# Splitting all eighteen expert tiles of pairs two to eight, with another opening and another order of loads, in an eight-core attention and expert kernel

## The chip, the cores and the metric

One Trainium2 chip; one program on all 8 cores, with no exchange between them. The metric is the device time of the slowest core, in microseconds (us). Each core has TensorE (PE, with its weight loads as PEld), VectorE (DVE), ScalarE (ACT), GpSimd (POOL) and SyncE (SP, which here only issues transfers).

## The reference

For x of shape 2 x 1024 x 256, the output is x + attention(xn) + experts(xn), where xn is x normalised over its 256 channels:

```
q_latent, kv_latent = xn @ wq_down, xn @ wkv_down            # ranks 192 and 64
q = [q_latent @ wq_nope, rope(q_latent @ wq_rope)]           # 16 heads, 128 + 64
k = [kv_latent @ wk_nope, rope(kv_latent @ wk_rope)]
v = kv_latent @ wv_up
attention = (softmax(causal(q @ k.T) / sqrt(192)) @ v) @ wo
w = softmax over the 8 largest of xn @ gate_w.T              # 32 experts
experts = sum over e of ((silu(xn @ wg[e].T) * (xn @ wu[e].T)) * w[e]) @ wd[e].T
```

## The kernel before, in words

Each core takes one of the two batches and every fourth of its tokens: 256 tokens of its own (QN) against 1024 keys. The 16 heads go in 8 pairs (loop `for p in range(PAIRS)`, p = 0 to 7), and the 32 x 96 rows of the experts in 24 tiles of 128 (IT). Tiles 0, 1, 2 (`BEFORE`) stand in the opening, the others in the pairs as `IN_PAIR` says: 3, 4, 5 in p = 0 as (a, b, c), 6, 7, 8 in p = 1, and so on to 15, 16, 17; then 18 and 19, 20 and 21 (a and c), 22 and 23 (a and b).

All orders are written out by hand: each engine has its own list of calls, and semaphores join them. What matters here:

- **PE** in pair p, with n = p + 1: `scores(p,0)`, `keys(n)`, `project_out(p-1)`, `gate_up(a)`, `scores(p,1)`, `queries_rope(n)`, `scores(p,2)`, the last tile's `down`, `queries_latent(n)`, `scores(p,3)`, `gate_up(b)`, `scores(p,4)`, `down(a)`, two `maxima(n,..)`, `fold_b(p)`, `values(p)`, two maxima, `gate_up(c)`, two maxima, `down(b)`, `add_sums(p)`, `fold_a(n+1)`, `turn_maxima(n)`.
- **A tile's gate and up products** (`gate_up`, L457 to L481) come in two forms. A plain tile multiplies float32 weights with float32 tokens (L480). A tile in `SPLIT` has its weights as a rounded high part `whi` (made by ACT in `weights_high`, L656) and a low part `wlo` (made by POOL in `weights_low`, L1004, which waits for `whi`), and takes three float32r passes (L472 to L474), after a wait for `w_lo`. There are two buffers of each, by `SPLIT_SLOT`.
- **The keys' rope** of the next pair: PE `keys` (L323), DVE `keys_in` (L776: shuffle and cosine product), POOL `rotate_keys` (L1016: per half of 512 keys one sine product and two sums), ACT `keys_hi` (L619).
- **POOL** in pair p: `rotate_keys(p+1)`, `add_probabilities` (L1029), `weights_low` of the next pair's a and b, `rope_weights_low(p+2)` (L1012).
- **ACT** in pair p, after `exponent(p,4)`: `take_fold_b(p)` (waits for PE's `fold_b`), `keys_hi(n,1)`, `rope_weights_hi(n+1)` (L603, waits for the load of `raw_a`), `weights_high` of the next pair's a and b, `half_tanh(c)`, `take_fold_a(n+1)`, `take_maxima(n)`.
- **SP** (L189 to L255) issues in order: the opening's loads, the routing weights to DRAM and back (`spread_routing`, six transfers each), and in each turn of its loop `raw_a` of pair p + 1, three `raw` tiles (each waits for a `down`), a group of routing rows, and `raw_b`.

The opening runs to the first `scores(0,0)`: layer norm, transposes, latents, routing, tiles 0 to 2 and the first pair's queries, keys and maxima.

Of the kernel before, what the change touches and what calls it, by code (L numbers as in the profile page):

```python
# [16 lines left out]
ALU = mybir.AluOpType  # L17
# [15 lines left out]
CH = 512  # L33
# [44 lines left out]
SPLIT = [t for tiles in IN_PAIR[1:] for t in tiles[:2] if t is not None]  # L78
SPLIT_SLOT = {t: slot for tiles in IN_PAIR[1:] for slot, t in enumerate(tiles[:2]) if t is not None}
# [9 lines left out]
def build(nc, d, out):  # L89
    ctx = ExitStack()  # L90
    with ctx:
# [98 lines left out]
        def _(sp):  # L190
# [17 lines left out]
            for t in range(1, SLOTS):  # L208
                sp.dma_start(raw[t][:, :], d["e"][t]).then_inc(w_loaded[t], 16)
            sp.dma_start(raw_a[1][:, :], d["a"][1]).then_inc(a_loaded[1], 16)  # L210
            for s in range(2):
                sp.dma_start(raw_b[s][:, :], d["b"][s]).then_inc(b_loaded[s], 16)
# [24 lines left out]
            for p, tiles in enumerate([BEFORE] + IN_PAIR):  # L237
                if p + 1 < PAIRS and p > 0:
                    sp.wait_ge(fa_ready, p)
                    sp.wait_ge(rope_wlo, p)  # L240
                    sp.dma_start(raw_a[(p + 1) % 2][:, :], d["a"][p + 1]).then_inc(a_loaded[(p + 1) % 2], 16)
                for t in tiles:
                    if t is not None and t + SLOTS < IT:
                        sp.wait_ge(down_done, t + 1)
                        sp.dma_start(raw[t % SLOTS][:, :], d["e"][t + SLOTS]).then_inc(w_loaded[t % SLOTS], 16)
                if p > 0 and p + 1 < len(ROUTED):
                    sp.wait_ge(h_done, ROUTED[p + 1][0] * TPG - (GROUP_SLOTS - 1) * TPG)
                    spread_routing(p + 1)
# [9 lines left out]
        def _(pe):  # L258
# [64 lines left out]
            def keys(n):  # L323

                pe.wait_ge(rope_wlo, n + 1)
                for c in range(2):
# [172 lines left out]
            keep_busy(26)  # L499
            turn(0, ps_s)  # L500
            keep_busy(10)
            pe.wait_ge(wkv_loaded, 16)
            key_latent(0, ps_gu)
            keep_busy(4)
            turn(2, [ps_v[:, k * QN:(k + 1) * QN] for k in range(2)])
            keep_busy(6)
            routing_logits()
            own_products()
            turn(1, ps_s)
            fold_a(0)  # L510
            key_latent(1, ps_s[0])
            gate_up(0)
            keys(0)
            queries_rope(0)
            queries_latent(0)
            turn_routing()
            value_latent()
            gate_up(1)
            gate_up(2)
            keep_busy(6)  # L520
            for u in range(NMAX):
                maxima(0, u)
            fold_a(1)
            turn_maxima(0)
            early = BEFORE[:]
# [53 lines left out]
        def _(act):  # L579
# [39 lines left out]
            def keys_hi(n, c):  # L619
                cols = slice(c * CH, (c + 1) * CH)  # L620
                for e in range(2):
                    act.wait_ge(k_sum, 4 * n + 2 * c + e + 1)
                    nc.scalar.activation(khi[n % 2][HALF[e], e, cols], kf[n % 2][HALF[e], e, cols], ACT.Copy).then_inc(k_hi, 1)  # L623
# [6 lines left out]
            def queries_latent_hi(n):  # L630
                act.wait_ge(ql_ready, n + 1)
                for e in range(2):
                    nc.scalar.activation(qhi[n % 2][HALF[1 - e], e, :], side(n, "QL")[0][HALF[1 - e], 0:QN], ACT.Copy).then_inc(ql_hi, 1)

# [35 lines left out]
            root(0)  # L670
            take_xT(0, ps_s)
            root(1)
# [3 lines left out]
            root(2)  # L676
# [4 lines left out]
            rope_weights_hi(0)  # L681
            act.wait_ge(latent_ready, 3)
            nc.scalar.activation(qlat_hi[:, :, :].rearrange("p k n -> p (k n)"), ps_y[:, :], ACT.Copy).then_inc(taken, 1)
            take_xT(1, ps_s)
            latent_full(0, ps_gu)
            take_fold_a(0)
# [5 lines left out]
            queries_latent_hi(0)  # L692
            act.wait_ge(w_turned, 1)
            nc.scalar.activation(wrows[:, :], ps_s[1][0:E, 0:QN], ACT.Copy).then_inc(w_rows, 1)
            keys_hi(0, 0)
            act.wait_ge(latent_ready, 5)
            nc.scalar.activation(vst[:, :, :], ps_v[:, :].rearrange("p (t m) -> p t m", t=KT), ACT.Copy, scale=D ** 0.5).then_inc(taken, 1)
            half_tanh(1)
            act.wait_ge(aux_loaded, 16)
            nc.scalar.activation(aux[:, :], auxraw[:, :], ACT.Copy).then_inc(aux_set, 1)  # L700
            queries_rope_hi(0)
            keys_hi(0, 1)
            half_tanh(2)
# [3 lines left out]
            for p in range(PAIRS):  # L707
                n, more = p + 1, p + 1 < PAIRS
                a, b, c = IN_PAIR[p]
                exponent(p, 0)  # L710
                if p > 0:
                    half_tanh(a)
                exponent(p, 1)
                exponent(p, 2)
                if p == 0:
                    half_tanh(a)
                    tokens_high()
                if more:
# [12 lines left out]
                if more:  # L731
                    for t in IN_PAIR[n][:2]:
                        weights_high(t)
                if c is not None:
                    half_tanh(c)
                if n + 1 < PAIRS:
                    take_fold_a(n + 1)
                if more:
                    take_maxima(n)

        @block.vector
        def _(dve):
# [45 lines left out]
            def first_rotation():  # L788

                cols = slice(0, CH)  # L790
                dve.wait_ge(k_in, 1)
                nc.vector.tensor_tensor(ksin[:, cols], ksin[:, cols], sink[:, cols], ALU.mult).then_inc(k_sin, 1)
                dve.wait_ge(k_in, 2)
                dve.wait_ge(k_sin, 1)
                for e in range(2):
                    nc.vector.tensor_tensor(kf[0][HALF[e], e, cols], kcos[HALF[e], cols], ksin[HALF[e], cols], ALU.add).then_inc(k_sum, 1)
# [141 lines left out]
            for t in BEFORE:  # L938
                weigh(t)
# [33 lines left out]
        def _(pool):  # L973
# [168 lines left out]
```

## Time and profile before

| | us |
|---|---|
| median of 3 runs (lowest, highest) | 226.46 (225.28, 226.81) |
| the profiled execution | 226.79 |
| its slowest core's span (core 4) | 225.0 |
| spans of cores 0 to 7 | 224.1, 221.8, 223.5, 220.1, 225.0, 221.3, 219.8, 222.9 |
| PE busy, of the span | 206.9 (92%) |
| DVE, ACT, POOL busy | 148.8, 107.8, 134.1 |

The span is the time from the first to the last instruction of a core. All rows below are of core 4. In the timeline, neighbouring instructions of one line are merged (x8 is eight of them), and starts are in us from the span's start. Matmuls overlap, so a group's own length is a little more than its distance to the next group.

### The profile page before, as it was taken

What the parts mean: (1) busy time and instruction counts of PE and PEld (TensorE: products, weight loads), DVE (VectorE), ACT (ScalarE), POOL (GpSimd) and SP (SyncE); (2) the same over time, 40 slices, a digit from 0 to 9 for tenths busy, and PEclk for the clock granted to TensorE, in tenths of its full rate; (3) what the DMA queues carried; (4) which work ended last, traced back from release to release, by engine and by line L of the source; (5) the groups of instructions that cost most, each with busy time, mean ns of one, the idle gap of its engine ahead of it and who ended that gap; (6) DMA issues with size and microseconds to landing.
All of it is one profiled execution on the core that took longest, in us unless ns stands there. A gap on an engine that the chain in (4) does not pass through costs nothing.

```text
span 225.0 us, 4115 instructions; the slowest of 8 cores (219.8 to 225.0 us)
## 1 busy us (share of the span) xinstructions
PE 206.9 (92%) x1398; PEld 173.8 (77%) x1398; DVE 148.8 (66%) x397; ACT 107.8 (48%) x250; POOL 134.1 (60%) x159
## 2 busy tenths in 40 slices
PE   3998685899999999899987999999999999997994
PEld 3975554689887988599757987898789779876982
DVE  2679757756549864886585757966697489447243
ACT  2246265063565543836262743665267544655320
POOL 6322351129983993689546985498549856982540
PEclk9999969589999999999999999999999999999999
DMA  3999952897411088204730393128513800000001
GB/s 113 241 315 329 304 140 67 229 202 193 142 66 70 7 135 252 74 0 123 219 122 0 76 207 143 42 53 195 160 56 118 222 2 0 3 1 1 3 0 47
DMA packets 13269, 26.29 MB, mean 117 GB/s; under 512 B 1824, under 2 KB 7744, under 8 KB 13248
## 3 DMA queue, kind: packets, MB, share of 16 engines
q1 hardware_dynamic: 13104, 25.96, 42.4%
q8 instruction: 11, 0.18, 0.3%
q14 instruction: 10, 0.08, 0.1%
q10 hardware_dynamic: 144, 0.07, 0.1%
HBM read 24.67 MB, written 0.29 MB: 111 GB/s over the span
## 4 chain that ended last, share of the span: by engine, by line
PE 71%; DMA 9%; DVE 7%; SPq 3%; POOL 3%; issue 3%; ACT 3%; DVEq 0%; ACTq 0%
PE ps_s L395 14%; PE ps_y L488 8%; DMA raw_a<-in_a 8%; PE ps_gu L480 7%; PE ps_v L409 5%; PE ps_m L367 5%; PE ps_s L401 4%; PE ps_y L454 3%; PE ps_m L447 3%; PE ps_m L320 3%; PE ps_y L277 3%; SPq L226 3%; POOL wlo L1010 2%; PE ps_gu L473 2%; PE ps_gu L474 2%
## 5 line engine op out<-in xcount | busy, mean ns | idle before, releaser
L840 DVE CUSTOM_DVE_ANT_0 ps_m<-ps_m,dmask 128x512 f32<-128x512 f32 x48 | 32.3, 714 | 24.2 <-PE ps_m L367 24.2
L395 PE MATMUL ps_s<-qf,kf 128*128 128x256 f32 (+7 forms) x256 | 43.1, 307 | 0.0
L1026 POOL TENSOR_TENSOR kf<-kcos,ksin 64x512 f32<-64x512 f32 x30 | 38.3, 1278 | 3.3
L1022 POOL TENSOR_TENSOR ksin<-ksin,sink 128x512 f32<-128x512 f32 x15 | 19.7, 1310 | 31.8 <-DVE ksin L785 31.3
L395 PEld LDWEIGHTS ps_s<-qf,kf 128*128 128x128 f32 x256 | 36.9, 193 | 1.1
L1043 POOL TENSOR_TENSOR psum<-psum,prob 128x384 f32<-128x384 f32 (+5 forms) x48 | 31.8, 663 | 8.0 <-ACT prob L649 1.5
L649 ACT ACTIVATE prob<-ps_s 128x512 f32<-128x512 f32 (+2 forms) x40 | 21.8, 546 | 17.9 <-PE ps_s L401 17.9
L480 PE MATMUL ps_gu<-xown,raw 128*128 128x256 f32 x96 | 24.5, 401 | 1.5 <-DVE hf L874 1.5
L488 PE MATMUL ps_y<-raw,hf 128*128 128x256 f32 x96 | 24.4, 380 | 0.0
L480 PEld LDWEIGHTS ps_gu<-xown,raw 128*128 128x128 f32 x96 | 19.0, 200 | 5.6 <-issue 2.6
L1010 POOL TENSOR_TENSOR wlo<-raw,whi 128x512 fp32r<-128x512 f32 x12 | 15.1, 1273 | 13.9 <-ACT whi L661 13.9
L367 PE MATMUL ps_m<-khi,qhi 128*128 128x512 f32 x48 | 19.7, 495 | 2.5 <-DVE nm L840 2.5
L642 ACT ACTIVATE auxm<-ps_m 1x512 fp32r<-1x512 f32 (+3 forms) x64 | 19.5, 386 | 3.6 <-PE ps_m L376 3.4
L667 ACT ACTIVATE th<-ps_gu 128x256 f32<-128x256 f32 x24 | 9.1, 381 | 25.1 <-PE ps_gu L474 15.3
L872 DVE SCALAR_TENSOR_TENSOR hf<-th,ps_gu 128x256 f32<-128x256 f32 x24 | 10.0, 418 | 16.7 <-ACT th L667 16.7
L623 ACT ACTIVATE khi<-kf 64x512 fp32r<-64x512 f32 x32 | 20.1, 627 | 0.6
L401 PE MATMUL ps_s<-auxm,aux 128*128 128x512 f32 (+2 forms) x40 | 19.5, 488 | 0.1
L488 PEld LDWEIGHTS ps_y<-raw,hf 128*128 128x128 f32 x96 | 18.0, 189 | 2.1 <-issue 0.2
L883 DVE TENSOR_TENSOR hf<-hf,routing 128x256 f32<-128x256 f32 x24 | 16.3, 686 | 1.4 <-DVE hf L874 0.5
L409 PEld LDWEIGHTS ps_v<-prob,vst 128*64 128x64 f32 x240 | 13.9, 137 | 3.1
L409 PE MATMUL ps_v<-prob,vst 128*64 128x64 f32 (+7 forms) x240 | 16.1, 286 | 0.0
L472 PE MATMUL ps_gu<-xhi,whi 128*128 128x256 f32 x48 | 14.8, 308 | 0.0
(143 smaller groups left out, 401.4 us busy)
## 6 DMA issues: line engine op xcount, KB each, us to landing
raw<-in_e SPq DMA_DIRECT2D x24, 384.0 KB, 4.3
raw_a<-in_a SPq DMA_DIRECT2D x8, 512.0 KB, 7.7
raw_b<-in_b SPq DMA_DIRECT2D x8, 480.0 KB, 7.0
routing<-wT_scratch SPq DMA_DIRECT2D x4, 192.0 KB, 4.5
routing<-wT_scratch SPq DMA_DIRECT2D x12, 64.0 KB, 3.6
routing<-wT_scratch SPq DMA_DIRECT2D x8, 96.0 KB, 4.6
routing<-in_xk SPq DMA_DIRECT2D x2, 256.0 KB, 3.8
routing<-in_xk SPq DMA_DIRECT2D x1, 512.0 KB, 9.6
```

What stands on the lines that cost most here:

```text
L367: nc.tensor.matmul(to[:, :], qhi[n % 2][:, e, tile * P:(tile + 1) * P], khi[n % 2][:, e, at:at + CH], start=True, stop=True).then_inc(mx_r ...
L395: nc.tensor.matmul(ps_s[U % 2][:, at:at + w], kf[b][:, e, keys_of], qf[b][:, e, own], start=at == 0, stop=False, skip_group_check=True)
L401: nc.tensor.matmul(ps_s[U % 2][:, 0:at], aux[:, :], auxm[:, UOFF[u]:UOFF[u] + at], start=False, stop=True, skip_group_check=True).then_inc ...
L409: mm = nc.tensor.matmul(ps[HALF[e], low:high], vst[:, kt, :], prob[:, at + low:at + high], start=start, stop=True, skip_group_check=True)
L480: mm = nc.tensor.matmul(ps_gu[:, at:at + QN], raw[s][:, w], xown[:, k, :], start=k == 0, stop=k == 1, skip_group_check=True)
L488: mm = nc.tensor.matmul(to, hf[t % HBUF][:, tokens], raw[s][:, wide], start=t == 0 and q == 0, stop=True, skip_group_check=True)
L623: nc.scalar.activation(khi[n % 2][HALF[e], e, cols], kf[n % 2][HALF[e], e, cols], ACT.Copy).then_inc(k_hi, 1)
L649: nc.scalar.activation(prob[:, UOFF[u]:UOFF[u] + UWIDE[u]], ps_s[U % 2][:, 0:UWIDE[u]], ACT.Exp).then_inc(exp_done, 1)
L840: nc.vector.tensor_tensor_reduce(out=s_ps[:, :], in0=s_ps[:, :], in1=bias, scale=-1.0, scalar=-MASKED, op0=ALU.add, op1=ALU.min, accum_out ...
L1022: nc.gpsimd.tensor_tensor(ksin[:, cols], ksin[:, cols], sink[:, cols], ALU.mult).then_inc(k_sin, 1)
L1026: nc.gpsimd.tensor_tensor(kf[n % 2][HALF[e], e, cols], kcos[HALF[e], cols], ksin[HALF[e], cols], ALU.add).then_inc(k_sum, 1)
L1043: nc.gpsimd.tensor_tensor(psum[:, :, STEP * kt:QN], before[:, :, STEP * kt:QN], of_tile, ALU.add).then_inc(added, 1)
```

## The change

Three parts. (1) `SPLIT` takes the c tiles 8, 11, 14, 17, 19 and 21 as well, 18 tiles in all, with the buffer by t % 2; ACT makes `whi` of tile a + 2, b + 2 and c + 2 in pair p, and POOL makes `wlo` of the previous pair's c + 2 behind the rotation, and of a + 2 and b + 2 at the pair's end, behind `rope_weights_low`. (2) The opening is ordered anew on four engines; the first half of the keys' rope starts before the second half's latent is ready; `down(0)` and `down(1)` move into the opening, between the maxima. (3) SP loads `raw_a` of pair p + 2 one turn of its loop earlier, and `raw` 3 to 5 and `raw_b` behind the routing.

```diff
-SPLIT = [t for tiles in IN_PAIR[1:] for t in tiles[:2] if t is not None]
-SPLIT_SLOT = {t: slot for tiles in IN_PAIR[1:] for slot, t in enumerate(tiles[:2]) if t is not None}
+SPLIT = [t for tiles in IN_PAIR[1:] for t in tiles if t is not None]
+SPLIT_SLOT = {t: t % 2 for t in SPLIT}
...
-            for t in range(1, SLOTS):
+            for t in range(1, len(BEFORE)):
                 sp.dma_start(raw[t][:, :], d["e"][t]).then_inc(w_loaded[t], 16)
...
             spread_routing(0)
+            for t in range(len(BEFORE), SLOTS):
+                sp.dma_start(raw[t][:, :], d["e"][t]).then_inc(w_loaded[t], 16)
             spread_routing(1)
+            for s in range(2):
+                sp.dma_start(raw_b[s][:, :], d["b"][s]).then_inc(b_loaded[s], 16)
...
-                if p + 1 < PAIRS and p > 0:
-                    sp.wait_ge(fa_ready, p)
-                    sp.wait_ge(rope_wlo, p)
-                    sp.dma_start(raw_a[(p + 1) % 2][:, :], d["a"][p + 1]).then_inc(a_loaded[(p + 1) % 2], 16)
+                if p + 2 < PAIRS:
+                    sp.wait_ge(fa_ready, p + 1)
+                    sp.wait_ge(rope_wlo, p + 1)
+                    sp.dma_start(raw_a[p % 2][:, :], d["a"][p + 2]).then_inc(a_loaded[p % 2], 16)
...
# tensor, opening
-            keep_busy(26)
+            keep_busy(20)
             turn(0, ps_s)
-            keep_busy(10)
+            keep_busy(6)
             pe.wait_ge(wkv_loaded, 16)
             key_latent(0, ps_gu)
-            keep_busy(4)
+            keep_busy(3)
             turn(2, [ps_v[:, k * QN:(k + 1) * QN] for k in range(2)])
-            keep_busy(6)
             routing_logits()
-            own_products()
             turn(1, ps_s)
             fold_a(0)
+            own_products()
             key_latent(1, ps_s[0])
+            keys(0, [0])
             gate_up(0)
-            keys(0)
+            keys(0, [1])
             queries_rope(0)
-            queries_latent(0)
             turn_routing()
             value_latent()
+            queries_latent(0)
             gate_up(1)
+            keep_busy(4)
+            for u in range(2):
+                maxima(0, u)
             gate_up(2)
-            keep_busy(6)
-            for u in range(NMAX):
+            for u in range(2, 4):
                 maxima(0, u)
+            down(0)
+            maxima(0, 4)
+            down(1)
+            maxima(0, 5)
             fold_a(1)
             turn_maxima(0)
-            early = BEFORE[:]
+            early = BEFORE[2:]
...
# scalar, in pair p
                     tokens_high()
+                weights_high(a + 2)
                 if more:
                     keys_hi(n, 0)
...
-                if more:
-                    for t in IN_PAIR[n][:2]:
-                        weights_high(t)
+                if b is not None:
+                    weights_high(b + 2)
                 if c is not None:
                     half_tanh(c)
+                    weights_high(c + 2)
...
# vector, opening
             latent_low(0, ps_gu)
-            keep_own()
             route_choice()
+            keys_in(0, 0)
             query_latent_low()
             fold_low(0)
             route_weights()
             latent_low(1, ps_s[0])
+            first_rotation()
             gate(0)
-            keys_in(0, 0)
-            first_rotation()
             keys_in(0, 1)
-            gate(1)
             queries_in(0)
             queries_sum(0)
-            queries_latent_full(0)
+            gate(1)
+            for u in range(2):
+                maximum(0, u)
+            weigh(0)
+            maximum(0, 2)
             gate(2)
-            for u in range(NMAX):
+            maximum(0, 3)
+            weigh(1)
+            for u in range(4, NMAX):
                 maximum(0, u)
...
# gpsimd, in pair p
             for p in range(PAIRS):
+                a, b, c = IN_PAIR[p]
                 if p + 1 < PAIRS:
                     rotate_keys(p + 1)
+                if p > 0 and IN_PAIR[p - 1][2] is not None:
+                    weights_low(IN_PAIR[p - 1][2] + 2)
                 if p == 0:
                     tokens_low()
                 for u in range(1, NU):
                     add_probabilities(p, u)
-                if p + 1 < PAIRS:
-                    for t in IN_PAIR[p + 1][:2]:
-                        weights_low(t)
                 if p + 2 < PAIRS:
                     rope_weights_low(p + 2)
+                weights_low(a + 2)
+                if b is not None:
+                    weights_low(b + 2)
```

Left out of the diff: in the opening `root(1)` moves ahead of `take_xT(0)` on ACT and the routing weights' copy ahead of the queries' latents; the own tokens' copy (`keep_own`) and one of the first half's two rope sums move from DVE to POOL; the first queries' full latent copy moves from DVE to ACT.

## Rows read from the trace of the kernel before

**Rows 1.** Busy time by stretch: pair 1 (69.67 to 92.22) and pairs 1 to 4 together.

```profile
core 4: us, PE busy (x) PEld busy (x) DVE busy (x) ACT busy (x) POOL busy (x), PEclk, DMA share, GB/s
69.67:92.22 22.55, 22.55 (x164) 19.40 (x163) 16.50 (x42) 12.36 (x30) 14.32 (x16) 1.00 0.51 116
69.67:163.65 93.98, 91.25 (x647) 77.77 (x646) 67.50 (x165) 48.79 (x116) 64.98 (x67) 1.00 0.44 113
```

**Rows 2.** Timeline of PE: its two idle times in pairs 2 and 3.

```profile
94.45 0.50 PE L330 MATMUL ps_m<-kvst,rope_hi 128*128 128x512 f32 x1 [0.90 <-POOL rope_lo L1014]
...
119.28 0.50 PE L330 MATMUL ps_m<-kvst,rope_hi 128*128 128x512 f32 x1 [1.69 <-POOL rope_lo L1014]
```

**Rows 3.** Timeline of SP: the issue of pair 3's raw_a.

```profile
81.57 0.37 SPq L241 DMA_DIRECT2D raw_a<-in_a  x1
```

**Rows 4.** Timeline of ACT in pair 1, from take_fold_b to rope_weights_hi.

```profile
84.64 0.39 ACT L617 ACTIVATE bfold<-ps_m 128x256 f32<-128x256 f32 x1 [1.81 <-PE ps_m L447]
85.05 1.29 ACT L623 ACTIVATE khi<-kf 64x512 fp32r<-64x512 f32 x2
89.82 0.52 ACT L607 ACTIVATE rope_hi<-raw_a 128x384 fp32r<-128x384 f32 x1 [3.49 <-DMA raw_a<-in_a]
```

**Rows 5.** Timeline of POOL in pair 1 and the beginning of pair 2.

```profile
72.44 1.30 POOL L1022 TENSOR_TENSOR ksin<-ksin,sink 128x512 f32<-128x512 f32 x1 [3.88 <-DVE ksin L785]
...
78.07 2.63 POOL L1026 TENSOR_TENSOR kf<-kcos,ksin 64x512 f32<-64x512 f32 x2
...
82.24 4.69 POOL L1043 TENSOR_TENSOR psum<-psum,prob 128x384 f32<-128x384 f32 x6
90.94 2.50 POOL L1010 TENSOR_TENSOR wlo<-raw,whi 128x512 fp32r<-128x512 f32 x2 [4.01 <-ACT whi L661]
93.41 0.99 POOL L1014 TENSOR_TENSOR rope_lo<-raw_a,rope_hi 128x384 fp32r<-128x384 f32 x1
```

**Rows 6.** Timeline of PE: tile b and fold_b to tile c, pair 1.

```profile
79.56 0.28 PE L472 MATMUL ps_gu<-xhi,whi 128*128 128x256 f32 x1
...
80.99 1.02 PE L395 MATMUL ps_s<-qf,kf 128*128 128x128 f32 x8
...
83.51 1.08 PE L447 MATMUL ps_m<-raw_b 96*64 96x256 f32 x8
...
87.11 1.89 PE L480 MATMUL ps_gu<-xown,raw 128*128 128x256 f32 x8
```

**Rows 7.** Timeline of PE: the plain tile b of pair 0.

```profile
56.73 1.89 PE L480 MATMUL ps_gu<-xown,raw 128*128 128x256 f32 x8
58.45 1.03 PE L395 MATMUL ps_s<-qf,kf 128*128 128x128 f32 x8
```

**Rows 8.** Timeline of DVE in the opening.

```profile
21.25 0.42 DVE L801 TENSOR_TENSOR qlat_lo<-ps_y,qlat_hi 128x256 fp32r<-128x256 f32 x1
...
23.63 0.69 DVE L769 SCALAR_TENSOR_TENSOR kvst<-ps_s,kvst 64x512 fp32r<-64x512 f32 x1
...
26.20 0.72 DVE L785 STREAM_SHUFFLE ksin<-ps_m 128x512 f32<-128x512 f32 x1
26.82 0.68 DVE L786 TENSOR_TENSOR kcos<-ps_m,cosk 128x512 f32<-128x512 f32 x1
```

**Rows 9.** Timeline of SP: the routing rows' transfers in the opening.

```profile
35.78 6.62 SPq L226 DMA_DIRECT2D routing<-wT_scratch  x12
```

**Rows 10.** Timeline of PE: idle times, first scores and three downs.

```profile
27.64 0.35 PE L335 MATMUL ps_m<-qlat_hi,fold_hi 128*128 128x256 f32 x1 [1.75 <-DVE kcos L786]
...
40.13 2.44 PE L367 MATMUL ps_m<-khi,qhi 128*128 128x512 f32 x4 [2.54 <-DVE nm L840]
...
45.04 1.72 PE L395 MATMUL ps_s<-qf,kf 128*128 128x256 f32 x4
...
50.14 2.75 PE L488 MATMUL ps_y<-raw,hf 128*128 128x256 f32 x12
```

**Rows 11.** Busy time by stretch, after those two idle times: columns as Rows 1.

```profile
28.00:32.00 4.00, 4.00 (x21) 3.19 (x21) 2.89 (x6) 2.76 (x6) 1.32 (x2) 0.67 0.72 167
40.00:44.00 4.00, 3.87 (x12) 2.65 (x12) 3.59 (x13) 0.00 (x0) 0.18 (x1) 0.50 0.90 246
```

More of the change, by code:

```diff
@@ L207, in _ @@
             sp.dma_start(auxraw[:, :], d["aux"]).then_inc(aux_loaded, 16)
-            for t in range(1, SLOTS):
+            for t in range(1, len(BEFORE)):
                 sp.dma_start(raw[t][:, :], d["e"][t]).then_inc(w_loaded[t], 16)
             sp.dma_start(raw_a[1][:, :], d["a"][1]).then_inc(a_loaded[1], 16)
-            for s in range(2):
-                sp.dma_start(raw_b[s][:, :], d["b"][s]).then_inc(b_loaded[s], 16)
             sp.wait_ge(w_rows, 1)
@@ L321, in fold_a, with keys @@
                 mm.then_inc(fa_ready, 1)
-            def keys(n):
+            def keys(n, halves=range(2)):
                 pe.wait_ge(rope_wlo, n + 1)
-                for c in range(2):
+                for c in halves:
                     if n == 0:
@@ L621, in keys_hi @@
                 for e in range(2):
-                    act.wait_ge(k_sum, 4 * n + 2 * c + e + 1)
+                    act.wait_ge(k_sum, 4 * n + 2 * c + (2 if (n, c) == (0, 0) else e + 1))
                     nc.scalar.activation(khi[n % 2][HALF[e], e, cols], kf[n % 2][HALF[e], e, cols], ACT.Copy).then_inc(k_hi, 1)
@@ L633, in queries_latent_hi, with queries_latent_full @@
                     nc.scalar.activation(qhi[n % 2][HALF[1 - e], e, :], side(n, "QL")[0][HALF[1 - e], 0:QN], ACT.Copy).then_inc(ql_hi, 1)
+            def queries_latent_full(n):
+                act.wait_ge(ql_ready, n + 1)
+                for e in range(2):
+                    nc.scalar.activation(qf[n % 2][HALF[1 - e], e, :], side(n, "QL")[0][HALF[1 - e], 0:QN], ACT.Copy).then_inc(ql_full, 1)
             def take_maxima(n):
@@ L670, in _ @@
             root(0)
+            root(1)
             take_xT(0, ps_s)
-            root(1)
+            root(2)
             act.wait_ge(transposed, 12)
@@ L675, in _ @@
             latent_hi(0, ps_gu)
-            root(2)
             act.wait_ge(std_done, 3)
@@ L681, in _ @@
             rope_weights_hi(0)
+            take_xT(1, ps_s)
+            take_fold_a(0)
             act.wait_ge(latent_ready, 3)
             nc.scalar.activation(qlat_hi[:, :, :].rearrange("p k n -> p (k n)"), ps_y[:, :], ACT.Copy).then_inc(taken, 1)
-            take_xT(1, ps_s)
             latent_full(0, ps_gu)
-            take_fold_a(0)
             act.wait_ge(route_step, QT + 1)
@@ L691, in _ @@
             half_tanh(0)
-            queries_latent_hi(0)
             act.wait_ge(w_turned, 1)
             nc.scalar.activation(wrows[:, :], ps_s[1][0:E, 0:QN], ACT.Copy).then_inc(w_rows, 1)
-            keys_hi(0, 0)
             act.wait_ge(latent_ready, 5)
             nc.scalar.activation(vst[:, :, :], ps_v[:, :].rearrange("p (t m) -> p t m", t=KT), ACT.Copy, scale=D ** 0.5).then_inc(taken, 1)
+            keys_hi(0, 0)
+            queries_latent_hi(0)
+            queries_latent_full(0)
             half_tanh(1)
+            queries_rope_hi(0)
             act.wait_ge(aux_loaded, 16)
             nc.scalar.activation(aux[:, :], auxraw[:, :], ACT.Copy).then_inc(aux_set, 1)
-            queries_rope_hi(0)
+            half_tanh(2)
             keys_hi(0, 1)
-            half_tanh(2)
             rope_weights_hi(1)
@@ L769, in latent_low @@
                 nc.vector.scalar_tensor_tensor(kvst[HALF[1], cols], ps[HALF[1], :], SCALE, kvst[HALF[1], cols].bitcast(F32), ALU.mult, ALU.subtract).then_inc(kvst_lo, 1)
-            def keep_own():
-                dve.wait_ge(xT_ready, 3)
-                nc.vector.tensor_copy(xown[:, :, :].rearrange("p k n -> p (k n)"), xqT[:, :, :].rearrange("p k n -> p (k n)")).then_inc(x_kept, 1)
             def keys_in(n, c):
@@ L794, in first_rotation @@
                 dve.wait_ge(k_sin, 1)
-                for e in range(2):
-                    nc.vector.tensor_tensor(kf[0][HALF[e], e, cols], kcos[HALF[e], cols], ksin[HALF[e], cols], ALU.add).then_inc(k_sum, 1)
+                nc.vector.tensor_tensor(kf[0][HALF[0], 0, cols], kcos[HALF[0], cols], ksin[HALF[0], cols], ALU.add).then_inc(k_sum, 1)
             def query_latent_low():
@@ L937, in _ @@
             fold_low(1)
-            for t in BEFORE:
-                weigh(t)
+            weigh(2)
             for p in range(PAIRS):
@@ L1010, in weights_low, with keep_own, first_sum @@
                 nc.gpsimd.tensor_tensor(wlo[s][:, :], raw[t % SLOTS][:, 0:2 * C], whi[s][:, :].bitcast(F32), ALU.subtract).then_inc(w_lo, 1)
+            def keep_own():
+                pool.wait_ge(xT_ready, 3)
+                nc.gpsimd.tensor_copy(xown[:, :, :].rearrange("p k n -> p (k n)"), xqT[:, :, :].rearrange("p k n -> p (k n)")).then_inc(x_kept, 1)
+            def first_sum():
+                cols = slice(0, CH)
+                pool.wait_ge(k_in, 2)
+                pool.wait_ge(k_sin, 1)
+                nc.gpsimd.tensor_tensor(kf[0][HALF[1], 1, cols], kcos[HALF[1], cols], ksin[HALF[1], cols], ALU.add).then_inc(k_sum, 1)
             def rope_weights_low(n):
@@ L1048, in _ @@
             mask_rows()
-            spread_rounded(0)
+            keep_own()
             rope_weights_low(0)
             pool.wait_ge(rope_wlo, 1)
+            spread_rounded(0)
             spread_full(0)
             spread_rounded(1)
+            first_sum()
             spread_full(1)
```

## The prediction

> **What bounds the kernel now.** I read the cores' spans first, then the busy time by stretch, then PE's timeline with its idle times, and last the timelines of POOL, ACT and SP, to see who is how late for what PE does next. In the busy time by stretch the reader is to see that PE is the bound from pair 1 on: 22.55 us of 22.55 in pair 1, and 91.25 of 93.98 us over pairs 1 to 4 [rows 1]. An undisturbed pair with three tiles is 22.55 us, so four of them would be 90.2; 3.8 us of the 93.98 are lost. Most of that is two idle times ahead of `keys`, 0.90 and 1.69 us, both put down to POOL's `rope_lo` [rows 2]. Their root is a load: SP issues the next `raw_a` at 81.57 [rows 3], behind three `raw` tiles and six routing transfers, and ACT's `rope_hi` waits for it until 89.82, 3.49 us [rows 4]. POOL's subtractions stand behind that.
>
> So POOL is busy only 14.32 us of 22.55 [rows 1], but what counts is when in the pair its results come. That is how I weigh the change.
>
> **The loads (part 3).** `raw_a` is issued a whole turn of SP's loop earlier; the waits ahead of it (`fold_a` and `rope_lo` of two pairs before) are over long before. The 3.49 us wait of ACT goes, and `keys` no longer waits: -3.8 us on core 4, to 22.55 a pair. What SP now issues behind it moves by one issue of 0.37 us [rows 3]. The other cores lose less there today (spans of 219.8 to 224.1), so for the slowest of eight the gain can be as little as 2; I take 3.8 and keep 2 as the other end.
>
> **The split of c (part 1), PE's own work.** A plain tile takes 58.45 - 56.73 = 1.72 us of PE [rows 7], a split one 80.99 - 79.56 = 1.43 [rows 6]: 0.29 less. Six more tiles are split: -1.7 us.
>
> **The split, tile b's wait.** The new POOL order makes b's low part in the same pair, behind `rotate_keys`. In pair 1 the rotation starts at 72.44 (2.77 us into the pair, as soon as DVE has shuffled) and its last two sums end at 78.07 + 2.63 = 80.70 [rows 5]. One `wlo` takes 2.50 / 2 = 1.25 us [rows 5], so b's low part is there at 81.95 at the earliest, 82.0 with the semaphore. PE is at b's products at 79.56 [rows 6]. Today this part is made a pair earlier and costs no wait. The new wait is 2.45 us, and PE has nothing that can pass it: queued behind it are `scores(p,4)`, `down(a)`, the next maxima, `fold_b` and `values`. It holds in pairs 1 to 4; pairs 5 and 6 have no b, and pair 7 no rotation. 4 x 2.45 = +9.8 us.
>
> **The split, tile c's wait.** c's low part comes behind `rope_weights_low(p+2)`, and this waits for ACT's `rope_hi`, which stands behind `take_fold_b` and `keys_hi(n,1)`, and so behind PE's `fold_b`. From `fold_b` at 83.51 [rows 6]: `bfold` starts 1.13 us later, `khi` ends at 86.34 [rows 4], `rope_hi` takes 0.52 [rows 4] once its load is in, `rope_lo` 0.99 and `wlo` 1.25 [rows 5]: 86.34 + 0.52 + 0.99 + 1.25 and some 0.1 of semaphores = 89.2, that is 5.7 us behind `fold_b`. PE reaches c's products 87.11 - 83.51 = 3.6 us behind `fold_b` [rows 6]. The wait is 2.1 us, whatever b's wait is, since both ends of it move with `fold_b`. POOL's additions don't hide it: they take 6.2 us (80.70 to 86.93 [rows 5]), start 1.3 us later behind b's part, and end at 88.2 while `fold_b` has moved by 2.45, so `rope_hi` is there at 89.3 only. Tiles 8, 11, 14 and 17 have this wait (19 and 21 are made behind a rotation long before): 4 x 2.1 = +8.4 us. Bounds of the two waits: below, nothing, if the times in POOL's rows were too long by over a third; above, 3.1 and 2.6, if a later shuffle or a longer `rope_lo` adds 0.5 to each.
>
> a's low part (next pair) has several us of room. ACT gets six `whi` more beside 12.36 us of work in 22.55 [rows 1], hidden; if they weren't, some 0.6 us each.
>
> **The clock.** In the opening PE pauses 1.75 us before 27.64 and 2.54 us before 40.13 [rows 10], and behind both the granted clock shows the lower level, 1.2 GHz: 0.67 on average over 28 to 32, and 0.50 over all of 40 to 44 [rows 11]. That cost 4 x 0.33 = 1.3 and 4 x 0.5 = 2.0 us in those windows. The pauses of 0.90 and 1.69 us in the pairs left the clock at 1.00 [rows 1, 2]. The eight new pauses of 2.1 to 2.45 us lie between. A fall behind b's wait is in part hidden, since c's wait absorbs what is slow between `fold_b` and c. I take 0.75 us a pause, 6 us in all; the ends are 0 and 2.0 each, 16.
>
> The Trainium skill, page "TensorE: Matmul & The Clock Gate", section "HAM oscillation — how this bites in real kernels", tells of a kernel whose wait in every tile let the clock fall each time anew, the cost being paid as often as there are tiles. By that rule all eight pauses would cost, against some of them by the rows. What that would make of the time is a rival below.
>
> **The opening (part 2).** Gain, certain: `down(0)` and `down(1)` leave pair 0, two thirds of the x12 group, which is 2.59 us long without its overlap (2.75 as printed [rows 10]): -1.7, if they fit between the maxima while PE waits for DVE there (2.54 us today [rows 10]). Gain, uncertain: six `keep_busy` fewer at the start, and POOL and ACT take work off DVE. Against it: DVE now stands at `keys_in(0,0)` until PE has done the second latent and the first keys, about 23.1 by my reckoning; then shuffle and product, 1.4 us [rows 8], then what takes from 21.25 to 24.32 today (query lows, fold low, routing weights, second latent's low part, 3.07 us [rows 8]). The second half's low part comes at 27.6 in place of 24.3, and PE has only `gate_up(0)` to fill the time: a pause of some 2.8 us where one of 1.75 was. And `maximum(0,2)` now stands behind `weigh(0)`, which waits for routing rows whose transfers start at 35.78 today [rows 9]; the routing weights reach DRAM earlier, with fewer loads ahead. Together I take -2 us for opening and pair 0, with +2 and -5 as ends.
>
> **Sum.** 226.8 (profiled execution; 225.0 span and 1.8 around it) - 3.8 - 1.7 + 9.8 + 8.4 + 6 - 2 = 243.5 us. Against the median of 226.46 the profiled execution is 0.3 long, which changes nothing. This is slower by 7.5%.
>
> **The rivals.**
> (A) The other side: POOL is in time. If b's and c's low parts are ready whenever PE comes, only the gains stay: 226.8 - 3.8 - 1.7 - 2 = 219.3. For it: POOL has 8 us free in each pair. Against it: the rotation alone ends 1.1 us after PE stands at b. It decides at a rotation of 5.8 us in place of 8.3.
> (B) The waits are there, and the clock stays at 2.4 GHz: 237.5. For it: 1.69 us did nothing.
> (C) Each pause costs 2.0 us: 253.5. For it: the row over 40 to 44, all at 0.50, and the rule named above.
> (D) Only b waits, c does not, because ACT's chain behind `fold_b` is shorter than reckoned: 243.5 - 8.4 and half of the clock's 6 = 232.
> (E) Gains and waits cancel, within 1%: it would take waits of under 1 us each.
>
> **How the numbers follow.** My forecast has 0.44, B 0.17, C 0.14, D 0.12, A 0.09, E 0.04. The range 231 to 254 holds the forecast, B, C and D, with the ends of the opening (-3 to +4 about my value) within them. Faster by over 1% is A (0.09), within 1% is E (0.04), slower by over 1% is the rest (0.87); 1% is about what a measurement of this kernel can tell from no change.
>
> **What would show each step.** In the profile after, PE's idle times should name POOL's `wlo` at L472 in pairs 1 to 4, twice in each, about 2.5 us at b and 2.1 at c, and pairs 1 to 4 should be about 26.8 us each without a fall of the clock. POOL's rows should show a `wlo` straight behind the rotation and one behind `rope_lo`. ACT's `rope_hi` should no longer wait for `raw_a`, and `keys` for nothing. The granted clock in pairs 1 to 4 should be under 1.00. I am wrong if PE is busy through pair 1, which would mean that POOL's results come sooner than its rows say, or if the waits are at another tile. Scores of pair 0 should start within 2 us of today's 45.04 [rows 10].

## The result, and the profile after

The changed kernel takes 245.68 us (median of 4 runs, 244.8 to 246.55) against 226.4 for the kernel before: 1.086 times as long, 95% interval 1.0805 to 1.0915. The forecast was 243.5, in a range of 231 to 254. The profiled execution is one of 244.8 us; its slowest core is core 5 with a span of 243.0, and all rows after this are of that core unless another is named. Some executions of a kernel run in a slower state with cores at a lower clock; they are left out of every median, interval and ratio from here on. Lines L474 to L476 are the split tiles' passes here, L1022 is `wlo`, L1046 and L1050 the rotation, L1067 the additions, L1038 `rope_lo`.

Busy time by stretch, the columns as in [rows 1]; the stretches are pairs 1, 2, 3, 4 and 5, each from the first scores of one pair to those of the next:

```profile
core 5: us, PE busy (x) PEld busy (x) DVE busy (x) ACT busy (x) POOL busy (x), PEclk, DMA share, GB/s
70.95:100.08 29.13, 23.99 (x168) 20.49 (x166) 15.73 (x44) 12.97 (x31) 17.80 (x18) 0.94 0.34 90
100.08:127.32 27.24, 22.72 (x168) 19.22 (x166) 16.20 (x42) 12.97 (x31) 17.73 (x18) 1.00 0.33 95
127.32:154.53 27.21, 22.72 (x168) 19.22 (x167) 16.12 (x42) 12.97 (x31) 17.69 (x18) 1.00 0.33 96
154.53:181.72 27.19, 22.71 (x168) 19.21 (x166) 16.10 (x42) 12.96 (x31) 17.68 (x18) 1.00 0.43 97
181.72:202.22 20.50, 20.03 (x152) 17.12 (x150) 14.53 (x38) 11.95 (x29) 16.28 (x17) 1.00 0.26 79
```

Pairs 1 to 4 take 110.8 us in place of 94.0 [rows 1], and PE is busy for 22.7 us of 27.2 where it was busy for all of 22.55. No engine is full: POOL has 17.7 of 27.2. PE's timeline, the beginnings of the b and c tiles in pairs 1 and 2, shows who held PE:

```profile
84.09 0.55 PE L474 MATMUL ps_gu<-xhi,whi 128*128 128x256 f32 x1 [3.10 <-POOL wlo L1022]
95.19 0.35 PE L474 MATMUL ps_gu<-xhi,whi 128*128 128x256 f32 x1 [2.04 <-POOL wlo L1022]
112.60 0.35 PE L474 MATMUL ps_gu<-xhi,whi 128*128 128x256 f32 x1 [2.48 <-POOL wlo L1022]
122.43 0.35 PE L474 MATMUL ps_gu<-xhi,whi 128*128 128x256 f32 x1 [2.04 <-POOL wlo L1022]
```

Pairs 3 and 4 have the same two waits, 2.45 and 2.04, then 2.44 and 2.04: eight waits, 18.6 us. POOL's timeline in pair 2 answers to [rows 5]:

```profile
102.84 1.31 POOL L1046 TENSOR_TENSOR ksin<-ksin,sink 128x512 f32<-128x512 f32 x1 [6.55 <-DVE ksin L795]
...
108.52 2.60 POOL L1050 TENSOR_TENSOR kf<-kcos,ksin 64x512 f32<-64x512 f32 x2
111.19 1.26 POOL L1022 TENSOR_TENSOR wlo<-raw,whi 128x512 fp32r<-128x512 f32 x1
...
120.07 1.00 POOL L1038 TENSOR_TENSOR rope_lo<-raw_a,rope_hi 128x384 fp32r<-128x384 f32 x1 [1.51 <-ACT rope_hi L615]
121.02 2.51 POOL L1022 TENSOR_TENSOR wlo<-raw,whi 128x512 fp32r<-128x512 f32 x2
```

b's `wlo` starts when the rotation ends and is done at 112.45; PE goes on at 112.60. c's, the first of the two at 121.02, starts when `rope_lo` is done, and that had waited for ACT. And POOL stood idle for 6.55 us ahead of the rotation, with b's `whi` ready from 97.80:

```profile
97.18 0.62 ACT L674 ACTIVATE whi<-raw 128x512 fp32r<-128x512 f32 x1
```

ACT's timeline in pair 1 answers to [rows 4]: the load is there, and the 3.49 us are gone.

```profile
90.51 0.38 ACT L625 ACTIVATE bfold<-ps_m 128x256 f32<-128x256 f32 x1 [1.81 <-PE ps_m L449]
90.92 1.28 ACT L631 ACTIVATE khi<-kf 64x512 fp32r<-64x512 f32 x2
92.23 0.53 ACT L615 ACTIVATE rope_hi<-raw_a 128x384 fp32r<-128x384 f32 x1
```

The opening, PE's timeline and one row of DVE's; it answers to [rows 10]:

```profile
26.15 0.77 PE L332 MATMUL ps_m<-kvst,rope_hi 128*128 128x512 f32 x1 [2.82 <-DVE kvst L784]
...
41.01 1.13 PE L490 MATMUL ps_y<-raw,hf 128*128 128x256 f32 x4 [3.15 <-DVE hf L892]
...
43.35 2.07 PE L490 MATMUL ps_y<-raw,hf 128*128 128x256 f32 x4 [0.98 <-DVE hf L892]
...
48.10 1.67 PE L397 MATMUL ps_s<-qf,kf 128*128 128x256 f32 x4
```

```profile
40.53 0.43 DVE L892 TENSOR_TENSOR hf<-hf,routing 128x256 f32<-128x256 f32 x1 [3.53 <-DMA routing<-wT_scratch]
```

PE pauses 2.82 us ahead of the keys' second half, as reckoned. Then `down(0)`, ahead of two maxima in PE's list, waits 3.15 us for `weigh(0)`, and this 3.53 us for the routing rows. The first scores start at 48.10, not 45.04. The two downs took their 1.7 us out of pair 0, so pair 1 starts at 70.95 where it started at 69.67. That is the slowest core: over all eight, pair 1 starts at 64.6 to 70.95 us, 68.7 in the median, where it started at 67.6 to 70.0, 69.0 in the median. The new opening widens the spread of the cores more than it moves them.

### The profile page after: what moved, and what is told of

It reads as the page before. It is cut to its first block, busy times and chain, and to the rows that moved or that the text cites. A ratio compares the mean times of both kernels' runs of the same rounds, so it can differ in the third digit from the quotient of the medians.

```text
span 243.0 us, 4149 instructions; the slowest of 8 cores (238.4 to 243.0 us)
## 1 busy us (share of the span) xinstructions
PE 205.8 (85%) x1403; PEld 173.2 (71%) x1403; DVE 144.8 (60%) x393; ACT 112.1 (46%) x258; POOL 143.4 (59%) x167
## 4 chain that ended last, share of the span: by engine, by line
PE 45%; POOL 25%; DVE 13%; DMA 6%; issue 4%; ACT 4%; SPq 2%; POOLq 0%; DVEq 0%; ACTq 0%
POOL kf L1050 11%; PE ps_s L397 7%; PE ps_y L490 6%; POOL ksin L1046 5%; POOL wlo L1022 5%; PE ps_gu L474 3%; PE ps_m L449 3%; PE ps_m L369 3%; DMA routing<-in_xq 3%; PE ps_gu L475 3%; PE ps_gu L476 3%; DMA routing<-wT_scratch 2%; PE ps_gu L482 2%; POOL psum L1067 2%; ACT khi L631 2%
## 5 line engine op out<-in xcount | busy, mean ns | idle before, releaser
L1046 POOL TENSOR_TENSOR ksin<-ksin,sink 128x512 f32<-128x512 f32 x15 | 19.7, 1315 | 45.0 <-DVE ksin L795 44.4
L1050 POOL TENSOR_TENSOR kf<-kcos,ksin 64x512 f32<-64x512 f32 x30 | 38.2, 1274 | 3.3
L474 PE MATMUL ps_gu<-xhi,whi 128*128 128x256 f32 x72 | 22.7, 316 | 18.6 <-POOL wlo L1022 18.6
L1067 POOL TENSOR_TENSOR psum<-psum,prob 128x384 f32<-128x384 f32 (+5 forms) x48 | 31.7, 661 | 8.3 <-ACT prob L662 1.8
L474 PEld LDWEIGHTS ps_gu<-xhi,whi 128*128 128x128 f32 x72 | 14.2, 197 | 21.7 <-issue 21.4
L490 PE MATMUL ps_y<-raw,hf 128*128 128x256 f32 x96 | 25.9, 393 | 4.1 <-DVE hf L892 4.1
L881 DVE SCALAR_TENSOR_TENSOR hf<-th,ps_gu 128x256 f32<-128x256 f32 x24 | 10.0, 418 | 24.6 <-ACT th L680 24.5
L1022 POOL TENSOR_TENSOR wlo<-raw,whi 128x512 fp32r<-128x512 f32 x18 | 22.6, 1270 | 0.5
L475 PE MATMUL ps_gu<-xlo,whi 128*128 128x256 f32 x72 | 20.8, 289 | 0.0
L476 PE MATMUL ps_gu<-xhi,wlo 128*128 128x256 f32 x72 | 20.8, 289 | 0.0
L369 PE MATMUL ps_m<-khi,qhi 128*128 128x512 f32 x48 | 18.5, 463 | 1.0 <-issue 1.0
L892 DVE TENSOR_TENSOR hf<-hf,routing 128x256 f32<-128x256 f32 x24 | 15.0, 624 | 4.6 <-DMA routing<-wT_scratch 3.5
L1038 POOL TENSOR_TENSOR rope_lo<-raw_a,rope_hi 128x384 fp32r<-128x384 f32 x8 | 8.0, 998 | 15.0 <-ACT rope_hi L615 15.0
```

Source lines behind the costliest of these rows:

```text
L369: nc.tensor.matmul(to[:, :], qhi[n % 2][:, e, tile * P:(tile + 1) * P], khi[n % 2][:, e, at:at + CH], start=True, stop=True).then_inc(mx_r ...
L474: nc.tensor.matmul(to, high[:, w], xhi[:, k, :], start=k == 0, stop=False, skip_group_check=True)
L475: nc.tensor.matmul(to, high[:, w], xlo[:, k, :], start=False, stop=False, skip_group_check=True)
L476: mm = nc.tensor.matmul(to, low[:, w], xhi[:, k, :], start=False, stop=k == 1, skip_group_check=True)
L490: mm = nc.tensor.matmul(to, hf[t % HBUF][:, tokens], raw[s][:, wide], start=t == 0 and q == 0, stop=True, skip_group_check=True)
L1022: nc.gpsimd.tensor_tensor(wlo[s][:, :], raw[t % SLOTS][:, 0:2 * C], whi[s][:, :].bitcast(F32), ALU.subtract).then_inc(w_lo, 1)
```

## The experiments

Twelve kernels, in three groups of four; each group ran together with the kernel before, and each ratio is to it. The first group ran on another chip than the other two. In the first group the ratios rest on two executions of the kernel before (225.4 and 225.7 us), so their intervals are wide. "Changed" is the kernel above, 245.7 us.

**1. b's low part ahead of the rotation.**

```diff
+                if p > 0 and IN_PAIR[p - 1][2] is not None:
+                    weights_low(IN_PAIR[p - 1][2] + 2)
                 if p + 1 < PAIRS:
                     rotate_keys(p + 1)
-                if p > 0 and IN_PAIR[p - 1][2] is not None:
-                    weights_low(IN_PAIR[p - 1][2] + 2)
```

> Theory (the order on POOL): tile b's low part is late only because it stands behind the keys' rotation. Ahead of the rotation it falls into POOL's idle time (6.55 us before the rotation of pair 2) and costs nothing: PE's four waits at b (3.10, 2.48, 2.45 and 2.44 us) and pair 1's fall of the clock (some 1.8 us) go, c's waits of 2.04 us stay: about 233.5 us. Rival (POOL has too much to do in a pair, wherever it stands): the rotation and all behind it come 1.3 us later, and PE waits elsewhere: 240 us or more.

Measured: 236.4 us, ratio 1.048 (1.0375 to 1.0592). POOL's timeline on the slowest core, core 3, from pair 1 into pair 2:

```profile
94.25 1.26 POOL L1022 TENSOR_TENSOR wlo<-raw,whi 128x512 fp32r<-128x512 f32 x1 [2.83 <-ACT whi L674]
...
100.69 1.31 POOL L1046 TENSOR_TENSOR ksin<-ksin,sink 128x512 f32<-128x512 f32 x1 [5.18 <-DVE ksin L795]
```

The subtraction lies in idle time, the rotation starts 2.75 us into the pair as before, no wait at b is left on PE, and c's is 2.04 to 2.16 (2.63 in pair 1). Pairs 2 to 4 are 24.5 to 24.7 us where the clock stays up. The theory's mechanism holds. The time is 2.9 us above its number, and the clock still falls: on core 3 pair 1 is 27.84 us and pair 4 26.22, where 25.1 and 24.65 are the lengths without a fall.

**2. c's low part ahead of `rope_weights_low`.**

```diff
-                if p + 2 < PAIRS:
-                    rope_weights_low(p + 2)
                 weights_low(a + 2)
+                if p + 2 < PAIRS:
+                    rope_weights_low(p + 2)
```

> Theory: tile c's low part is late only because it stands behind the low part of the rope weights, which waits for ACT's chain behind fold_b. Ahead of it, it is ready at about 119.8 in pair 2, and PE comes to c at 120.2: the four waits of 2.04 us go, b's stay: about 237 us. Rival (c's wait is b's wait handed on: POOL is late by b's 1.3 us and the additions, so c would wait as long in either order): 245 us.

Measured: 238.86 us, ratio 1.061 (1.0511 to 1.0709). POOL's timeline on the slowest core, core 0, pair 2:

```profile
115.89 1.27 POOL L1022 TENSOR_TENSOR wlo<-raw,whi 128x512 fp32r<-128x512 f32 x1
118.78 1.02 POOL L1038 TENSOR_TENSOR rope_lo<-raw_a,rope_hi 128x384 fp32r<-128x384 f32 x1 [1.62 <-ACT rope_hi L615]
```

The subtraction is done 1.62 us before `rope_lo` can start. c's waits are gone, b's are 2.44 to 2.46 on this core. So the two waits have two separate causes in the order, and neither is the other handed on.

**3. Both.** `weights_low` for b ahead of the rotation, `weights_low(a + 2)` for c right behind it, and no more at the pair's end.

```diff
+                if p > 0 and IN_PAIR[p - 1][2] is not None:
+                    weights_low(IN_PAIR[p - 1][2] + 2)
                 if p + 1 < PAIRS:
                     rotate_keys(p + 1)
-                if p > 0 and IN_PAIR[p - 1][2] is not None:
-                    weights_low(IN_PAIR[p - 1][2] + 2)
+                weights_low(a + 2)
...
                 if p + 2 < PAIRS:
                     rope_weights_low(p + 2)
-                weights_low(a + 2)
```

> b's low part ahead of the rotation, c's behind it and ahead of the additions. Theory: no wait for a low part is left, pairs 1 to 4 take about 22.3 us each in place of 27.2 to 29.1: 224 to 225 us, a little under the kernel before. Rival (POOL's total work bounds a pair with three split tiles): pairs of 24 us or more, 231 us or more.

Measured: 223.0 us, ratio 0.990 (0.982 to 0.9978). Busy time by stretch, core 7, pairs 1 and 2:

```profile
core 7: us, PE busy (x) PEld busy (x) DVE busy (x) ACT busy (x) POOL busy (x), PEclk, DMA share, GB/s
70.41:92.66 22.25, 22.25 (x168) 19.31 (x167) 15.92 (x43) 12.96 (x31) 18.15 (x19) 1.00 0.48 117
92.66:114.89 22.23, 22.23 (x167) 19.29 (x166) 15.75 (x42) 12.95 (x31) 18.14 (x19) 1.00 0.44 119
```

PE is busy throughout with the same eighteen split tiles, and POOL does 18.1 us in 22.2. Its total was never the bound. A pair is 0.3 us shorter than the 22.55 of before [rows 1], the 0.29 that a split tile is cheaper for PE.

**4. The pairs' part alone, with the opening of before.** The kernel before with the diff's parts for `SPLIT`, for ACT and POOL in the pairs, and for `raw_a`.

> The kernel before with the split of eighteen tiles, the new POOL and ACT order in the pairs and the early raw_a, but with its own opening and its own loads there. What it lacks against the changed kernel is the new opening. Theory A (as predicted: the new opening gives 2 us): 247.7 us. Theory B (the opening gives less than nothing, since first scores started at 48.1 in place of 45.0 and two downs of 1.7 us have left pair 0): 244.4 us.

Measured: 242.7 us (242.6, 242.7 and 246.2), ratio 1.081 (1.060 to 1.1024). The median is below theory B, but the interval holds both. Its profile has the same 2.45 and 2.04 us at b and c, in pairs of 27.2, and in pair 1 as well, where the changed kernel waits 3.10 at b. On two of the cores one pair is 31.4 us long at the same two waits. Busy time by stretch, core 6, pairs 2 and 3:

```profile
94.00:121.22 27.22, 22.71 (x168) 19.21 (x167) 16.20 (x42) 12.97 (x31) 17.73 (x18) 1.00 0.35 98
121.22:152.67 31.45, 26.97 (x168) 23.20 (x166) 15.97 (x42) 12.97 (x31) 17.67 (x18) 0.84 0.30 81
```

Experiment 7 asks what the opening is worth with less noise.

**5. The early load alone.** The kernel before with the diff's four lines for `raw_a`.

> The kernel before with the early load of raw_a alone. Theory: PE's idle times ahead of the keys (up to 2.6 us on a core) go, pairs 1 to 4 take 22.55 us each on every core, the slowest core gains what it lost there: about 224 us, ratio 0.99. Rival (something else on the same queue or on POOL then comes as late): pairs 2 and 3 keep their 23.7 and 25.0 us on some core, ratio 1.00.

Measured: 223.29 us, ratio 0.990 (0.9881 to 0.9916). PE's starts of scores are 22.53 or 22.54 us apart in pairs 1 to 4 on all eight cores. This is the whole gain that the change had to give in the pairs, but for 0.3 us a tile.

**6. The two downs back in pair 0**, on top of experiment 3, and `weigh(0)` to `weigh(2)` behind the maxima.

```diff
-            for u in range(2, 4):
-                maxima(0, u)
-            down(0)
-            maxima(0, 4)
-            down(1)
-            maxima(0, 5)
+            for u in range(2, NMAX):
+                maxima(0, u)
...
-            early = BEFORE[2:]
+            early = BEFORE[:]
```

> The kernel with both waits removed (223.5 us), and down(0), down(1) and their weighing back behind the maxima, as in the kernel before; the rest of the opening stays new. Theory: the maxima no longer wait for the routing rows (3.3 and 1.0 us of PE's time there), pair 0 gets 1.7 us back: 221.5 us. Rival (other steps of the new opening set the first scores, the maxima only fill the time): 223.5 us or more.

Measured: 221.6 us, ratio 0.9825 (0.979 to 0.9861). The first scores start at 40.5 to 42.9 us; in experiment 3 it was 42.3 to 47.6. Some of it is lost again ahead of pair 1's maxima, on core 3:

```profile
57.62 0.70 PE L369 MATMUL ps_m<-khi,qhi 128*128 128x512 f32 x2 [2.11 <-DMA kf<-kf]
```

**7. Both waits removed, with the opening and the loads of before.**

> The kernel with both waits removed, with the whole opening and its loads as before. Theory: the new opening is worth nothing as it stands; pair 1 starts at 70 us at the latest in place of 70.4: 223 us. As predicted (the new opening gives 2 us): 225.5 us.

Measured: 223.41 us, ratio 0.990 (0.9878 to 0.9922), the same ratio as experiment 3 with the new opening. So with both waits removed the new opening is worth nothing that these intervals show. The six more split tiles are not to be seen either beside experiment 5: PE saves 0.3 us in each, but in pair 5, which has two tiles, POOL's additions end later, behind the subtraction for tile 20, and PE waits 0.66 us for them.

**8. b's subtraction made twice.**

```diff
+                if again:
+                    nc.gpsimd.tensor_tensor(wlo[s][:, :], raw[t % SLOTS][:, 0:2 * C], whi[s][:, :].bitcast(F32), ALU.subtract).then_inc(w_again, 1)
```

> The changed kernel, with POOL's subtraction for tile b made twice in each pair. PE's wait at b should grow by one such subtraction, 1.26 us, to 3.7 us, since POOL is what it waits for: pairs 2 to 4 of 28.5 us, 250.7 us in all. If the length of a pause decides on the clock (3.1 us brought it down in 7 of 8 cores, 2.45 and 2.04 us in none), it falls in each pair as well, at some 1.6 us: 256 us. If not, 251 us.

The second subtraction writes the same values again. It stands behind each rotation, so also in pairs 5 and 6, for tiles 19 and 21.

Measured: 259.3 us, ratio 1.151 (1.1476 to 1.1545). PE's wait at b in pair 3, core 6, from the longest execution (263.6 us):

```profile
149.36 0.55 PE L474 MATMUL ps_gu<-xhi,whi 128*128 128x256 f32 x1 [3.78 <-POOL wlo L1025]
```

From 2.45 to 3.78: what POOL takes longer at this place, PE waits longer. The total is 8.6 us above the 250.7 of the four waits at b. Two causes are in the profile: PE waits 1.80 us for POOL's additions in pairs 5 and 6, where it was 0.47 and 0.54, and the granted clock is 0.89 to 0.94 in pairs 2 to 4 on every core.

**9. The copies of the latents early**, on top of 6: `lat_copied` and the four copies of `khi` and `kf` ahead of `raw` 3 to 5.

> The kernel of the last but two (both waits removed, two downs back, 222.4 us), with the copies of the latents for the second pair (khi, kf) issued before raw 3 to 5 and raw_b, not behind them. Theory: the wait for kf's copy of up to 2.1 us ahead of the maxima of pair 1, which only some cores had, goes, and with it the spread of the cores at the start of pair 1 (65.6 to 68.6 us): 221 us. Rival (the loads behind the copies then come late for tile 3 in pair 0): 222.4 us or more.

Measured: 220.4 us, ratio 0.973 (0.9692 to 0.9761). No core waits for a copy in pair 0 any more, and pair 1 starts at 63.2 to 67.8 us.

**10. VectorE's low parts first**, on top of 9.

```diff
-            keys_in(0, 0)
             query_latent_low()
             fold_low(0)
-            route_weights()
             latent_low(1, ps_s[0])
+            keys_in(0, 0)
+            route_weights()
             first_rotation()
```

> The same, and on VectorE the low parts of the queries' latents, of the fold and of the second half's latents ahead of the first half's keys_in. Theory: PE's 2.8 us pause ahead of the keys' second half, and the half clock behind it, come from this order; without it the first scores start 1.5 to 3 us earlier: 219 us. Rival (the routing chain or the queries set the first scores): 221 us.

Measured: 218.98 us, ratio 0.967 (0.9642 to 0.9691), the fastest of all. PE's 2.8 us pause is gone. The first scores start 1.5 us earlier as the median of the eight cores (39.4 in place of 40.9), at the lower end of what was expected: PE now waits for ACT's rounded queries ahead of the first maxima, so the rival is part of the truth. The slowest core, core 3:

```profile
32.03 0.70 PE L369 MATMUL ps_m<-khi,qhi 128*128 128x512 f32 x2 [1.98 <-ACT qhi L632]
```

**11. Another spacing of the same waits.** Six matmuls more at tile c in the changed kernel.

```diff
+                    for _ in range(6 if t in (8, 11, 14, 17) else 0):
+                        nc.tensor.matmul(ps_gu[:, 0:QN], high[:, 0:P], xhi[:, 0, :], start=True, stop=False, skip_group_check=True)
```

> The changed kernel with six more matmuls (0.7 us) at tile c in pairs 1 to 4, overwritten by the ones behind them; both waits of each pair stay as long as they are. If the length of a pause alone decides on the clock, pairs 2 to 4 are 27.9 us and no fall comes in them: 248.5 us. If it was the spacing of the pauses that kept the clock up there (27.2 us a pair), some pairs now show a fall of 1.6 us or more, as with one pause a pair: 250 to 254 us.

Measured: 253.37 us, ratio 1.119 (1.1143 to 1.1239). The waits in pairs 2 to 4 are 2.45 and 2.04 as before. Busy time by stretch, pairs 2, 3 and 4 of core 6:

```profile
95.06:126.10 31.04, 26.56 (x173) 22.84 (x172) 16.16 (x42) 12.94 (x31) 17.67 (x18) 0.89 0.26 84
126.10:157.14 31.04, 26.55 (x173) 22.92 (x172) 15.99 (x42) 12.95 (x31) 17.84 (x18) 0.89 0.29 85
157.14:188.02 30.88, 26.39 (x173) 22.86 (x172) 16.17 (x42) 12.95 (x31) 17.68 (x18) 0.89 0.32 85
```

The granted clock is 0.89 where it was 1.00, and a pair 31.0 us where 27.9 was to be expected. The length of a pause alone doesn't decide. Whether it is the spacing of the two pauses or the longer pair that brings the falls, this edit can't tell, as it changes both.

**12. Twelve split tiles in the new order.** The changed kernel with the old `SPLIT` (the buffer still by t % 2); b's low part stays behind the rotation.

> The changed kernel with its new orders, but twelve split tiles as before (no c tile). Theory: b waits 2.45 us as before, since its low part still stands behind the rotation; c has none; pairs of 25.2 us and a fall of the clock in one or two of them: 238 to 240 us. Rival (the six more subtractions on POOL cause the waits at b too): 228 us or less.

Measured: 239.09 us, ratio 1.057 (1.0533 to 1.0604). Core 7, pair 2:

```profile
107.45 0.35 PE L474 MATMUL ps_gu<-xhi,whi 128*128 128x256 f32 x1 [2.44 <-POOL wlo L1022]
```

b waits as long without the six subtractions more. It is the place in the list, not the number of tiles; c's part of the change is worth the other 6.6 us (245.7 - 239.1).

## Why the prediction was right, and where its terms were off

**The mechanism** was forecast with its two places, and both were found there. Experiments 1, 2 and 12 show that each wait comes and goes with its own line in POOL's list, 3 and 7 that without the two waits pairs 1 to 4 are back at 22.24 to 22.45 us. Rival A, POOL in time, is what experiment 3 made true.

**The terms**, on the profiled slowest cores, 243.0 - 225.0 = 18.0 us of span, for which the forecast was 16.7:

| | predicted | measured |
|---|---|---|
| early `raw_a` | -3.8 | pairs back at 22.54 in experiment 5, -3.7 on core 4; -2.5 in time |
| cheaper c tiles | -1.7 | -0.3 a tile in pairs 1 to 4 (22.24 in place of 22.54); -0.3 in pairs 5 and 6 together, where PE waits 0.47 and 0.54 us for POOL's additions |
| wait at b, 4 times | +9.8 | 3.10 + 2.48 + 2.45 + 2.44 = +10.5 |
| wait at c, 4 times | +8.4 | 4 x 2.04 = +8.2 |
| rest of the two delays | not reckoned | 27.21 - 22.24 - 2.45 - 2.04 = 0.48 a pair, +1.9 |
| clock | +6 | 29.13 - 22.24 - 5.14 - 0.48 = +1.3, in pair 1 alone |
| opening and pair 0 | -2 | 70.95 - 69.67 = +1.3 |

**The clock** was the step that was mis-sized most, 6 us for 1.3. In the profiled execution it fell in pair 1 alone on the slowest core, and on no core in pairs 2 to 4; the granted clock under 1.00 that the forecast named as a sign for pairs 1 to 4 is there in pair 1 only. I had taken one price for each pause. Seven cores of eight had a fall in pair 1: it was 29.1 to 32.2 us there and 27.88 on core 7, the one without, so the falls cost 1.3 to 4.3 us. The page "TensorE: Matmul & The Clock Gate", section "HAM oscillation — how this bites in real kernels", of the Trainium skill tells of waits of some 3 to 5 us, each of which let the clock fall. At the waits nearest to that, 3.10 to 3.12 us in pair 1, this trace agrees on seven cores of eight. The rule was stretched in the forecast to waits of 2.1 to 2.45 us, and in the 24 pairs 2 to 4 of the eight cores, at 2.45 and 2.04, the clock did not fall.

**The opening** was wrong in its sign on the slowest core: the first scores start 3.1 us later, where I had said within 2. The pause ahead of the keys' second half was reckoned at 2.8 and is 2.82. What failed is the condition, "if they fit between the maxima": the downs stand in PE's list ahead of the maxima they should fill time for, and the routing rows come 3.5 us too late for that. I had named that wait and counted nothing for it. Experiments 6, 9 and 10 show what was to be had there: from 223.0 to 219.0 us. And the opening reaches into pair 1, which I had not reckoned: with the opening and loads of before (experiment 4) all eight cores wait 2.43 to 2.45 us at b in pair 1, without a fall of the clock, where the changed kernel waits 3.10 to 3.12 and the clock falls on seven. Which part of the new opening does this was not isolated.

**The rest of the two delays**, 0.5 us a pair, comes mostly from how a wait is measured. The forecast's 2.45 and 2.1 are distances between starts. The printed idle time begins only at the modelled end of the matmul before, so it is shorter than the delay. In pair 2, which starts at 100.08, with the starts of b and c shown above:

```profile
116.62 1.08 PE L449 MATMUL ps_m<-raw_b 96*64 96x256 f32 x8
```

b's products start 12.52 us into the pair, before the change 9.89 [rows 6]: 2.63 later. c's start 5.81 us behind `fold_b`, before 3.60: 2.21 more. The two delays are 0.29 above the forecast's 2.45 and 2.1, and 0.32 above the printed waits, 2.48 and 2.04. That is most of the 0.48; the rest is that each tile behind a wait takes 1.50 us in place of 1.43.

The clock, 4.7 us too dear, stands against the opening, 3.3 us too cheap, and 2.7 us of smaller terms. That the total of 243.5 comes so near to 245.7 is in part luck.

## What to carry to other kernels

An engine that is idle for over 9 us of 27 in a pair can still hold the bound one for 4.5: before work is put on it, write down when each result is due and what stands ahead of it in its list, its waits included. When a consumer waits, look for idle time of the producer earlier in the loop where the inputs are already there; here two moved lines were worth 22 us. And a filler for an idle stretch must not stand in order ahead of the work it waits beside, unless its own inputs are surely there.

## What the runs showed of the hardware that I had not expected

Whether the clock falls does not follow from the length of PE's pauses alone. A fall is a stretch in which the clock is granted at the lower level, 1.2 GHz; the mean over its pair is then 0.94 or less. Counted in pairs 2 to 4 of the eight cores, in the one profiled execution of each kernel:

| kernel | pauses, us | pair without a fall, us | pairs with a fall, of 24 | cost of it, us |
|---|---|---|---|---|
| changed | 2.45 and 2.04 | 27.2 | 0 | |
| experiment 4 | 2.45 and 2.04 | 27.2 | 2 | 4.2 |
| experiment 11 | 2.45 and 2.04, 0.7 us more work at c | 27.9 | 18 | 1.6 to 3.1 |
| experiment 2 | 2.45 | 24.9 | 11 | 1.6 |
| experiment 12 | 2.45 | 25.2 | 19 | 1.6 |
| experiment 1 | 2.04 to 2.17 | 24.6 | 8, one on each core | 1.6 |

A clean example of one fall, experiment 2, core 0, pairs 1 and 2:

```profile
72.28:97.20 24.92, 22.47 (x168) 19.30 (x166) 16.11 (x42) 12.95 (x31) 17.74 (x18) 1.00 0.41 103
97.20:123.75 26.55, 24.09 (x168) 20.82 (x167) 16.07 (x42) 12.96 (x31) 17.98 (x18) 0.94 0.37 100
```

Less idle time, then, can bring more falls: with one of the two pauses gone there were 8, 11 or 19 of 24 where there had been none. But rows 1 and 2 of the table differ with the same pauses in pairs of the same length, so the pauses and their rhythm do not settle it either. What decides in a given pair was not isolated. In the totals this is not clear of the noise: removing c's waits returned 6.8 us where they alone are 8.2, removing b's 9.3 where they are 10.5, and both ratios have intervals of 2 us and more to each side.
